# Gram products with T's high and low parts side by side in one matmul of 512 columns

**Profile.** The page is one execution under the profiler, slowest core; times in us unless marked ns, Lnnn a source line. Parts: engine busy times, 40 slices in busy tenths (PEclk is TensorE's granted clock), DMA queues, the critical chain, the costliest instruction groups (busy, mean ns, idle before and its releaser), DMA issues.

```text
span 1121.2 us, 20351 instructions
## 1 busy us (share of the span) xinstructions
PE 1093.7 (98%) x5569; PEld 937.4 (84%) x5569; DVE 887.6 (79%) x1784; ACT 528.3 (47%) x996; POOL 515.7 (46%) x1047
## 2 busy tenths in 40 slices
PE   9999999999999999999999999999999999999992
PEld 8878888888888888888888888888888888888871
DVE  5577878888878888887888887888888888888764
ACT  5332445554444555444455444455544445554443
POOL 2123554454554445455444545544545544453531
PEclk9999999999999999999999999999999999999996
DMA  9242345554554554465455445455545545553433
GB/s 252 51 136 72 104 127 161 157 166 120 162 160 134 164 159 153 120 176 145 145 163 155 149 132 178 129 159 154 166 125 157 159 136 164 159 151 106 140 113 131
DMA packets 165662, 162.43 MB, mean 145 GB/s; under 512 B 17536, under 2 KB 114944, under 8 KB 165632
## 3 DMA queue, kind: packets, MB, share of 16 engines
q1 hardware_dynamic: 165632, 162.06, 49.4%
HBM read 112.00 MB, written 50.00 MB: 144 GB/s over the span
## 4 chain that ended last, share of the span: by engine, by line
PE 95%; DVE 1%; POOL 1%; issue 1%; ACT 1%; DVEq 0%; POOLq 0%; ACTq 0%
PE ring L364 46%; PE ring L383 10%; PE ring L384 10%; PE ring L385 10%; PE gram_ps L396 5%; PE gram_ps L398 5%; PE gram_ps L397 5%; PE ring L446 1%; PE gram_ps L364 0%; PE turn_ps L438 0%; PE turn_ps L364 0%; ACT wo_raw L627 0%; POOL wl_raw L1147 0%; DVE v_lo L710 0%; ACT s_l L643 0%
## 5 line engine op out<-in xcount | busy, mean ns | idle before, releaser
L1158 POOL TENSOR_TENSOR xt_lo<-xt_whole,xt_hi 128x512 fp32r<-128x512 f32 x128 | 162.1, 1298 | 318.3 <-ACT xt_hi L548 318.3
L364 PE MATMUL ring<-xt_hi,u_hi 128*128 128x512 f32 x640 | 249.0, 389 | 0.0
L364 PE MATMUL ring<-xt_lo,u_hi 128*128 128x512 f32 x640 | 249.0, 389 | 0.0
L364 PE MATMUL ring<-xt_hi,u_lo 128*128 128x512 f32 x640 | 249.0, 389 | 0.0
L710 DVE TENSOR_TENSOR t_lo<-ring,t_hi 128x512 fp32r<-128x512 f32 x256 | 170.5, 676 | 77.1 <-ACT t_hi L548 76.8
L548 ACT ACTIVATE t_hi<-ring 128x512 fp32r<-128x512 f32 x256 | 152.9, 597 | 166.5 <-PE ring L364 162.2
L548 ACT ACTIVATE v_hi<-ring 128x512 fp32r<-128x512 f32 x128 | 76.6, 598 | 311.0 <-PE ring L385 311.0
L383 PE MATMUL ring<-wvo_hi,xt_hi 128*128 128x512 f32 x512 | 199.8, 390 | 0.0
L384 PE MATMUL ring<-wvo_lo,xt_hi 128*128 128x512 f32 x512 | 199.6, 390 | 0.0
L385 PE MATMUL ring<-wvo_hi,xt_lo 128*128 128x512 f32 x512 | 199.2, 389 | 0.0
L396 PE MATMUL gram_ps<-t_hi,xt_hi 128*128 128x256 f32 x512 | 144.9, 283 | 1.5 <-DVE t_lo L710 1.5
(11 more groups left out here) (150 smaller groups left out, 1860.6 us busy)
## 6 DMA issues: line engine op xcount, KB each, us to landing
x_blocks<-in_x SPq DMA_DIRECT2D x256, 128.0 KB, 4.1
wo_raw<-in_x SPq DMA_DIRECT2D x64, 256.0 KB, 4.5
wv_raw<-in_x SPq DMA_DIRECT2D x64, 256.0 KB, 4.2
out_y<-wo_raw SPq DMA_DIRECT2D x64, 256.0 KB, 4.5
out_y<-wv_raw SPq DMA_DIRECT2D x64, 256.0 KB, 4.4
turn_dram<-block_turned SPq DMA_DIRECT2D x62, 256.0 KB, 2.1
whole_turned<-turn_dram SPq DMA_DIRECT2D x248, 64.0 KB, 2.0
wl_raw<-coef_dram SPq DMA_DIRECT2D x31, 512.0 KB, 4.3
```

Source lines behind the costliest of these rows:

```text
L364: last = nc.tensor.matmul(out, lhsT, rhs, start=(n == 0), stop=(n == len(pairs) - 1))
L1158: nc.gpsimd.tensor_tensor(xt_lo[parity][:, :, b], xt_whole[b][:], xt_hi[parity][:, :, b].bitcast(F32), ALU.subtract).then_inc(xt_lo_made, 1)
```

**Old kernel.**

| What | us |
| --- | --- |
| median of 3 runs (lowest to highest) | 1124.64 (1122.36 to 1124.86) |
| the profiled execution's own time | 1122.95 |
| its span | 1121.2 |
| TensorE matmuls busy | 1093.7 (98%), x5569 |
| VectorE busy | 887.6 (79%) |
| ScalarE busy | 528.3 (47%) |
| GpSimd busy | 515.7 (46%) |
| Gram matmuls, 128x256, three lines, x512 each | 144.9 each, mean 283 ns |
| ScalarE copy of 128x512 from PSUM, x256 | 152.9, mean 597 ns |
| VectorE subtract of 128x512 with PSUM, x256 | 170.5, mean 676 ns |
| share of TensorE in the chain that ended last | 95% |

**Computes.**

```python
z_l, z_g = h @ W_lang.T, h @ W_grav.T
v = h @ W_V.T
zn = z_l / max(norm(z_l), EPS)
A_l = max(zn @ zn.T, 0) * not_eye
d2 = max(sq + sq.T - 2 * z_g @ z_g.T, 0)      # sq: squared norms of z_g
A_g = exp(-d2 / (2 * sigma**2)) * not_eye
K = w * row_stochastic(A_l * adj) + (1 - w) * row_stochastic(A_g * adj)
y = layernorm(x + (K @ v) @ W_O.T)
```

**Patch.** T's high and low parts become one tile, so that a Gram chunk's x_hi multiplies both in one matmul of 512 columns; its second half (x_hi T_lo) lands beside the first in the same PSUM bank. The third product, x_lo T_hi, keeps 256 columns and adds to the first half. `gram_ps` grows from two banks to four, and the two banks used for turning are now part of it. In each iteration but the last, ScalarE copies the second halves of two graphs to SBUF (`copy_parts`, twice), and VectorE adds the first halves to that (`sum_parts`, twice); what follows reads the sum from SBUF. The last iteration keeps the three matmuls of 256 columns. TensorE now waits for `pq_made` ahead of the Grams, and for `mask_t_made` ahead of the first ones.

```diff
-        t_hi = sb("t_hi", [P, C, GB, A, N], F32R)
-        t_lo = sb("t_lo", [P, C, GB, A, N], F32R)
+        t_parts = sb("t_parts", [P, 2, C, GB, A, N], F32R)
+        t_hi, t_lo = t_parts[:, 0], t_parts[:, 1]
 
...
-        q_g = in_wg[:, 3 * GB * N:4 * GB * N].rearrange("p (b n) -> p b n", b=GB)
+        pq = in_wg[:, 2 * GB * N:4 * GB * N].rearrange("p (a b n) -> p a b n", a=A, b=GB)
+        p_g, q_g = pq[:, 0], pq[:, 1]
...
-        turq_ps = psum("turq_ps", [P, GB, N])
-        gram_ps = psum("gram_ps", [P, GB, A, N])
-        turn_ps = psum("turn_ps", [P, GB, N])
-
-        gram_flat = gram_ps[:].rearrange("p b a n -> p (b a n)")
-        turn_flat = turn_ps[:].rearrange("p b n -> p (b n)")
+        gram_ps = psum("gram_ps", [P, GB, 2, A, N])
+        gram_flat = gram_ps[:].rearrange("p b h a n -> p (b h a n)")
+        gram_last = gram_flat[:, :2 * D].rearrange("p (b a n) -> p b a n", b=GB, a=A)
+        turn_ps, turq_ps = (gram_flat[:, i * D:(i + 1) * D].rearrange("p (b n) -> p b n", b=GB) for i in (2, 3))
...
             def gram(g, parity, b, chunks):
 
-                out = gram_ps[:, b].rearrange("p a n -> p (a n)")
                 for c in chunks:
                     xh, xl = xt_hi[parity][:, c, b], xt_lo[parity][:, c, b]
                     th = t_hi[:, c, b].rearrange("p a n -> p (a n)")
                     tl = t_lo[:, c, b].rearrange("p a n -> p (a n)")
-                    nc.tensor.matmul(out, xh, th, start=(c == GRAM_ORDER[0]), stop=False)
-                    nc.tensor.matmul(out, xh, tl, start=False, stop=False)
-                    last = nc.tensor.matmul(out, xl, th, start=False, stop=(c == GRAM_ORDER[-1]))
-                if c == GRAM_ORDER[-1]:
-                    last.then_inc(gram_made, 1)
+                    first, last = c == GRAM_ORDER[0], c == GRAM_ORDER[-1]
+                    if g is LAST:
+                        out = gram_last[:, b].rearrange("p a n -> p (a n)")
+                        nc.tensor.matmul(out, xh, th, start=first, stop=False)
+                        nc.tensor.matmul(out, xh, tl, start=False, stop=False)
+                    else:
+                        out = gram_ps[:, b, 0].rearrange("p a n -> p (a n)")
+                        nc.tensor.matmul(gram_ps[:, b].rearrange("p h a n -> p h (a n)"), xh,
+                                         t_parts[:, :, c, b].rearrange("p h a n -> p h (a n)"), start=first, stop=False)
+                    done = nc.tensor.matmul(out, xl, th, start=False, stop=last)
+                    if last:
+                        done.then_inc(gram_made, 1)
 
...
             def iteration(g, parity, before=2, last=False):
                 if before:
 
-                    pe.wait_ge(s_made, g)
-                    pe.wait_ge(q_made, g)
+                    pe.wait_ge(pq_made, 2 * g)
+                else:
+                    pe.wait_ge(mask_t_made, 1)
...
+            def copy_parts(g, half):
+
+                graphs = slice(2 * half, 2 * half + 2)
+                act.wait_ge(gram_made, GB * g + 2 * half + 2)
+                if g is not 0:
+                    act.wait_ge(d_made, g)
+                nc.scalar.activation(pq[:, :, graphs].rearrange("p a b n -> p b a n"), gram_ps[:, graphs, 1], ACT.Copy)\
+                    .then_inc(parts_copied, 1)
 
...
             def iteration(g, parity, before=2, ahead=True):
-                if before == 2:
-                    for b in range(GB):
-                        centre(g - DEPTH, parity, b)
+                for half in range(2):
+                    copy_parts(g, half)
+                    if before == 2:
+                        centre(g - DEPTH, parity, 2 * half)
+                        centre(g - DEPTH, parity, 2 * half + 1)
...
+            def sum_parts(g, half):
+
+                graphs = slice(2 * half, 2 * half + 2)
+                dve.wait_ge(parts_copied, 2 * g + half + 1)
+                both = pq[:, :, graphs].rearrange("p a b n -> p b a n")
+                nc.vector.tensor_tensor(both, gram_ps[:, graphs, 0], both, ALU.add).then_inc(pq_made, 1)
+
             def mask_diagonal(g, half):
+
+                graphs = slice(2 * half, 2 * half + 2)
+                dve.wait_ge(pq_made, 2 * g + half + 1)
+                nc.vector.tensor_tensor(p_diag[:, graphs], pq[:, :, graphs].rearrange("p a b n -> p b a n"),
+                                        ident[:].unsqueeze(1).unsqueeze(1).broadcast_to([P, 2, A, N]), ALU.mult)\
+                    .then_inc(diag_masked, 1)
+
...
                 nc.vector.transpose(block_turned[:, 0, :, graphs].rearrange("p j b r -> p b j r"),
-                                    by_blocks(gram_ps[:, graphs, 0])).then_inc(turned_blocks, 1)
+                                    by_blocks(p_g[:, graphs])).then_inc(turned_blocks, 1)
 
             def make_q(g):
-                nc.vector.tensor_tensor(q_g, gram_ps[:, :, 1], over_nodes(diag[:, :, 1]), ALU.subtract)\
+                nc.vector.tensor_tensor(q_g, q_g, over_nodes(diag[:, :, 1]), ALU.subtract).then_inc(q_made, 1)
+
...
             def add_s(g):
                 dve.wait_ge(turn_loaded[0], 16 * C * (g + 1))
-                nc.vector.tensor_tensor(by_blocks(s_l[:]), by_blocks(gram_ps[:, :, 0]),
+                nc.vector.tensor_tensor(by_blocks(s_l[:]), by_blocks(p_g),
...
+                sum_parts(g, 0)
                 mask_diagonal(g, 0)
                 turn_blocks_p(g, 0, not before)
+                sum_parts(g, 1)
                 mask_diagonal(g, 1)
                 turn_blocks_p(g, 1, not before)
```

More of the change, by code:

```diff
@@ L167, in attention_layernorm @@
         ring = [psum(f"ring{i}", [P, D]) for i in range(RING)]
-        turq_ps = psum("turq_ps", [P, GB, N])
-        gram_ps = psum("gram_ps", [P, GB, A, N])
-        turn_ps = psum("turn_ps", [P, GB, N])
-        gram_flat = gram_ps[:].rearrange("p b a n -> p (b a n)")
-        turn_flat = turn_ps[:].rearrange("p b n -> p (b n)")
+        gram_ps = psum("gram_ps", [P, GB, 2, A, N])
+        gram_flat = gram_ps[:].rearrange("p b h a n -> p (b h a n)")
+        gram_last = gram_flat[:, :2 * D].rearrange("p (b a n) -> p b a n", b=GB, a=A)
+        turn_ps, turq_ps = (gram_flat[:, i * D:(i + 1) * D].rearrange("p (b n) -> p b n", b=GB) for i in (2, 3))
+        turn_flat = gram_flat[:, 2 * D:3 * D]
         g_ps = [[ring[d][:, G_FROM[d]:] for d in range(C)],
@@ L194, in attention_layernorm @@
         y_stored = [sem(f"y_stored{b}") for b in range(GB)]
+        parts_copied, pq_made = sem("parts_copied"), sem("pq_made")
         xt_turned, t_made, v_made, o_made = sem("xt_turned"), sem("t_made"), sem("v_made"), sem("o_made")
@@ L611, in copy_pl @@
                 act.wait_ge(xt_lo_made, GB * NG)
-                nc.scalar.activation(p_l[:, graphs], gram_ps[:, graphs, 0], ACT.Copy).then_inc(pl_copied, 1)
+                nc.scalar.activation(p_l[:, graphs], gram_last[:, graphs, 0], ACT.Copy).then_inc(pl_copied, 1)
+            def copy_parts(g, half):
[5 more added lines that the diff above has]
+                    .then_inc(parts_copied, 1)
             def exp_g(g):
@@ L801, in _, with mask_diagonal_last @@
             nc.vector.tensor_copy(mask_t[:], turn_ps[:, 0]).then_inc(mask_t_made, 1)
-            def mask_diagonal(g, half):
+            def sum_parts(g, half):
[3 more added lines that the diff above has]
+                nc.vector.tensor_tensor(both, gram_ps[:, graphs, 0], both, ALU.add).then_inc(pq_made, 1)
+            def mask_diagonal(g, half):
+                graphs = slice(2 * half, 2 * half + 2)
[3 more added lines that the diff above has]
+                    .then_inc(diag_masked, 1)
+            def mask_diagonal_last(g, half):
                 graphs = slice(2 * half, 2 * half + 2)
@@ L807, in mask_diagonal @@
                 nc.vector.tensor_tensor(p_diag[:, graphs].rearrange("p b a n -> p (b a) n"),
-                                        gram_ps[:, graphs].rearrange("p b a n -> p (b a) n"),
+                                        gram_last[:, graphs].rearrange("p b a n -> p (b a) n"),
                                         ident[:].unsqueeze(1).broadcast_to([P, 2 * A, N]), ALU.mult)\
@@ L833, in turn_blocks_p, with make_q_last @@
                 nc.vector.transpose(block_turned[:, 0, :, graphs].rearrange("p j b r -> p b j r"),
-                                    by_blocks(gram_ps[:, graphs, 0])).then_inc(turned_blocks, 1)
+                                    by_blocks(p_g[:, graphs])).then_inc(turned_blocks, 1)
             def make_q(g):
-                nc.vector.tensor_tensor(q_g, gram_ps[:, :, 1], over_nodes(diag[:, :, 1]), ALU.subtract)\
+                nc.vector.tensor_tensor(q_g, q_g, over_nodes(diag[:, :, 1]), ALU.subtract).then_inc(q_made, 1)
+            def make_q_last(g):
+                nc.vector.tensor_tensor(q_g, gram_last[:, :, 1], over_nodes(diag[:, :, 1]), ALU.subtract)\
                     .then_inc(q_made, 1)
@@ L1030, in last_iteration @@
                 means(g - DEPTH)
```

(6 more changed lines are left out.)

**Outcome.** New time over old: 1.0138, so slower.

The kernel became slower: 1139.09 us as the median of 4 runs (1137.64 to 1141.96) against 1123.5 us for the kernel before, now of 4 runs too (1122.17 to 1124.86), a ratio of 1.0138 (95% interval 1.0117 to 1.0159). The profiled execution took 1140.35 us, its span is 1138.0 us.

The account below looks back on a forecast made before the run. The prediction took TensorE to bound the kernel in the steady state. From 1124.64 us it took 6.2 us for merged matmuls and added 1.7 us for the mask wait and 0.3 us for first iterations: about 1120.4 us, range 1117.5 to 1124.5.

Parts of the forecast that it names:

- TensorE would save 0.0125 us for each merged pair: TensorE's Grams: one matmul of 512 columns takes 0.227 us where two of 256 took 0.239 us, saving 0.0125 us.
- the term of 6.2 us in the sum: TensorE's Grams: the saving for 16 merged pairs in each of 31 iterations, 6.2 us off the path.
- The first Grams would wait for the transposed mask: Start of the kernel: the first Grams wait for mask_t, whose copy ends at 51.40 us, losing 1.7 us once.
- The 0.3 us allowed beside it for the first iterations: First iterations: an allowance of 0.3 us because VectorE has less room there.
- The 1.3 us ahead of the masking would be absorbed: After an iteration's last Gram: copy and addition delay masking some 1.3 us, absorbed in VectorE's 1.92 us wait for T.
- The strongest way to the slow side: T parts: half of the 1.3 us reaches them in 31 iterations, TensorE loses 20 us, about 1139 us; slower's chance 0.12.

**Why the prediction was wrong.**

**What was forecast:** 1120.4 us (1117.5 to 1124.5), faster by 6.2 us of TensorE's time less 2 us at the start. Measured: 1139.09 us, 15.6 us slower than the kernel before.

**The main cause:** GpSimd's work of the iteration came late, and VectorE waited for it in the middle of the sequence of low parts of T, with which it frees TensorE's PSUM buffers. In that sequence VectorE also makes the language edges, out of the similarity matrix S that GpSimd has scaled. GpSimd's work towards the scaled S starts from a value of VectorE, the seed of an inverse root. The change puts ScalarE's copy and VectorE's addition, 1.35 us, ahead of that seed, and GpSimd's chain from the seed to the scaled S took another 1.31 us longer (13.25 instead of 11.94 us). The scaled S had been ready 2.02 us on average before VectorE started the language edges; now VectorE waits about 0.8 us for it (29 of 31 iterations, 23.9 us in all), and its language edges, which follow, take 1.56 us on average instead of 1.04 us beside GpSimd's next instruction. TensorE's aggregations stall for the buffers: 3.30 us on average instead of 2.72 us. What shows it is an exchange of two VectorE instructions in the complete change, so that the one that needs nothing of GpSimd goes first: 1122.33 us instead of 1139.09 us, with all copies and additions in place. The same exchange in the kernel before changed nothing (1123.68 against 1123.39 us).

**The account:** from the first Gram of the second iteration to that of the last, 30 iterations, TensorE took 989.5 us before and 1003.5 us after, 14.0 us more: 0.58 us per iteration lost in the aggregations, less what the Grams gained. The first Grams waited 1.5 us for the transposed mask. Together that is 15.5 us, beside 15.6 us between the medians. The spans of the two profiled executions differ by 16.8 us; another 1.4 us of it lies ahead of that wait, in the setup, whose length varied between executions: the wait begins at 51.2 us here, and at 50.0 to 55.2 us in the other kernels that have it.

**Step by step.**
- *TensorE would save 0.0125 us for each merged pair, 0.20 us per iteration.* Right in direction, too large in size. The Gram stage went from 5.75 to 5.64 us, and with the merged matmul alone, copies and additions (and with them x_hi T_lo) left out, the iteration took 32.83 instead of 32.95 us. That is 0.12 us per iteration. The prediction took 0.227 us for a matmul of 512 columns from the aggregations; in the Gram stage a merged one takes 5.64 / 16 - 0.1196 = 0.233 us. So the term of 6.2 us in the sum measured 0.12 x 31 = 3.7 us.
- *The first Grams would wait for the transposed mask, 1.7 us once.* Right, and nearly so in size: the profile has a wait of 1.5 us there. The 0.3 us allowed beside it for the first iterations had no row behind it and was not needed: from the first Gram of the first iteration to that of the second it was 32.0 us before and after.
- *The 1.3 us ahead of the masking would be absorbed by the 1.92 us in which VectorE waits for the first T part.* This is the step that failed. The delay itself was sized rightly (1.35 us), but it was followed along VectorE alone. It also went through GpSimd, and in one iteration read instruction by instruction it grew by 0.40 us in VectorE's wait for the row scale and by 0.45 us in the masked S, which ran into GpSimd's instruction. So 2.2 us had to go into 1.92 us; and then, past the idle time, it came back through the language edges, as 0.80 us of waiting on average. The edges' own running beside GpSimd changed less: the two that stand first among the T parts took 2.06 us together before and 2.26 us after.
- *The strongest way to the slow side, half of the delay reaching the T parts in every iteration, would give 1139 us.* In size this is what happened, and by luck: the half was a guess, no reason was given for it, and GpSimd was not named. The amount of VectorE's work is not the reason. With as much work on VectorE ahead of the T parts, but behind the root seed, the kernel took 1124.31 us (the masks and the turned P left x_hi T_lo out there).

Slack of one engine was thus read as slack of the loop. The kernel before had 1.92 us on VectorE and 2.02 us on the way from the root seed over GpSimd to the language edges. That second way was not looked at, and there the delay did not stay at 1.35 us but became 2.66 us, because GpSimd's chain ran slower as well. As an estimate from these numbers, neither half of the delay alone would have used up the 2.02 us.

Of the longer-running VectorE instructions, the Trainium skill (SBUF — State Buffer, Who interferes with whom) says that a VectorE instruction with two SBUF inputs contends with a GpSimd instruction that reads SBUF, that the ports they share are an exclusive lock, and that the order of issue decides which of the two blocks. The traces agree: the masked S, with both inputs in SBUF, took 0.69 us at 97.20 us of the kernel before, where GpSimd's instruction started after it and took 1.55 us instead of 1.04 us; after the change it took 1.67 us with GpSimd's scaling of the edges already under way. That scaling itself took 3.02 us instead of 2.55 us for its two instructions. The change also fed such meetings: what VectorE used to read from PSUM for Q and S it now reads from SBUF, and GpSimd's first step after the seed took 0.57 us instead of 0.20 us beside the subtraction for Q.

**What stays open:** no run parts the two halves of the scaled S's lateness, the later seed and the slower chain on GpSimd. That the slower chain comes from VectorE's new SBUF reads is read from the instructions that ran beside each other, not from a run. The 0.66 us of TensorE's stall, however, is the wait and not the meeting of the two engines: with the exchange the two edge instructions ran 2.50 us on average instead of 2.33 us, only the wait of 0.80 us was gone. Why a merged matmul takes 0.233 us and not 0.227 us wasn't isolated either: its moving operand is in two pieces, but the first value matmuls after the Grams, in the kernel before too, start as far apart (516.27, 516.50, 516.74 us).

**What to carry to other kernels.**

When work is put ahead of a value that another engine starts from, follow that value to the other engine and back, and compare the delay with the slack at every place where it comes back, not only with the idle time of the engine that does the new work. Where a change moves an input of VectorE from PSUM to SBUF, also look at which GpSimd instructions run beside it, as they may take longer without having more to do. An engine at 48% can be the late one: what counts is when it is asked, and what its consumer stands in front of. Where an instruction that waits for another engine stands in the sequence that frees TensorE's buffers, put one that waits for nothing ahead of it: that cost nothing here and was worth 17 us.

**What the runs showed of the hardware.**

- Two matmuls of 256 columns against one of 512: 2 x 0.1196 = 0.239 us against 0.227 to 0.233 us. Merging saves 0.006 to 0.012 us for a pair, though the weight load of the second goes too.
- The kernel before has 125 VectorE instructions of 128x512 f32 with both inputs in SBUF that make the masked S and the edges. The 60 that started while a GpSimd instruction of 1.0 us or more was under way took 1.13 to 1.74 us, each what was left of GpSimd's instruction and 0.54 to 0.55 us on top. The other 65 took 0.67 to 0.69 us, and of the 19 GpSimd instructions that began while one of them ran, 18 took 1.5 to 1.8 us instead of 1.0 to 1.3 us. So the later of the two pays, and a shift of a microsecond moves the cost to another instruction: in the iteration shown the gravity edges had it before (1.74 us), the masked S and the language edges after (1.67 and 1.70 us).
- GpSimd's small instructions pay too: one on 128x4 took 0.57 us instead of 0.20 us beside such a VectorE instruction.
- Taking a wait of 0.83 us away by reordering GpSimd gave a wait of 2.09 us on ScalarE in its place, and the kernel took 1144.42 us.
